# Scan step sizes from one rounded matmul over stacked parts of rows and weights, with the first half of the image loaded first

## The chip, the cores and the metric

The kernel runs as one program on the 8 cores of a Trainium2 chip, two dies of four cores. Each core works on its own part and writes its own output. The metric is the device time of the slowest core in microseconds, and the figure that kernels are compared by is the median over several runs. TensorE's clock has two levels, 1.2 and 2.4 GHz, and the profile gives the granted clock as a share of 2.4 GHz.

Engine names are those of the profile: PE (TensorE) with PEld, its weight loads, DVE (VectorE), ACT (ScalarE), POOL (GpSimd) and SP (SyncE, which issues the loads here).

## The reference

The network has four layers, of which the change touches one part of the last, a selective scan over a 56x56 image of 192 channels in four directions (rows, columns, and both backwards):

```python
x_dbl = jnp.einsum('kcd,bkdl->bkcl', x_proj_w, xs)
dts, Bv, Cv = jnp.split(x_dbl, [R, R + N], axis=2)            # R = 12, N = 4
dt = jnp.einsum('kdr,bkrl->bkdl', dt_proj_w, dts) + dt_proj_b[None, :, :, None]
dt = jax.nn.softplus(dt)
A = -jnp.exp(A_log)
def step(h, inp):
    dt_t, u_t, B_t, C_t = inp
    dA = jnp.exp(dt_t[..., None] * A)
    h = dA * h + dt_t[..., None] * B_t[:, :, None, :] * u_t[..., None]
    return (h, jnp.einsum('bkdn,bkn->bkd', h, C_t))
ys = _selective_scan(xs, dt, A, Bv, Cv) + Ds[None, :, :, None] * xs
```

The line that makes `dt` from 12 rows `dts` and the weights `dt_proj_w` is the step size; the change is in how it is made.

## The kernel before

The stage is the function `scans`. It runs after all other stages but one; `scan_outputs` follows it. Each core writes half of an image (28 of 56 rows), but a scan needs what comes before it, so directions are run over the whole image where they have to be.

The 192 channels are two tiles: tile 0 (u = 0) has 128 channels on 128 partitions, tile 1 (u = 1) has 64 channels, with two of the four states side by side. Positions are cut into chunks of 448 (8 rows or columns of 56). A section is one tile in one direction k; their order is (0,0), (0,2), (0,1), (0,3), (1,2), (1,1), (1,3), (1,0). Directions 0 and 2 go by rows, 1 and 3 by columns ("turned": the rows and columns of the operand are swapped as it is read). Direction 0 stops at the core's half (4 chunks, the last of half size), the others have 7. A unit is one chunk with two states: two units per chunk in tile 0 (units 0 to 49), one in tile 1 (25 units). Unit 0 is the first one, units 0 to 7 are section (0,0), and unit 10 belongs to the second chunk of section (0,2).

Per chunk g, one chain makes the step size:

- `step` on PE (L3775): one float32 matmul of the 48 rows `s_dtt` with the weights `s_wd` into the single bank `s_pd`.
- `parts` and `softened` on ACT (L3873, L3874, L3879, L3881): relu, abs, exp and log of it. In tile 1 the relu is made on DVE (`relu`, L3995).
- `step_size` and `step_input` on POOL (L4014, L4025): the sum of both, and its product with the input `s_xt`.

Per unit j:

- `spread_b` and `spread_c` on PE (L3795, bf16) copy one row of B or C over all partitions, into `s_pb` and `s_pc`.
- `feed` on DVE (L3957): step input times B, in `s_pb`. `scan` on DVE (L3975): two scans. `read` on DVE (L3985, L3987): the states times C.
- `decay` on ACT (L3893): two exponentials. `evacuate` on ACT (L3912) takes the summed output from the bank `s_py`. `column` on ACT (L3861) copies B and C into column order during section (0,0).
- `add` on PE (L3820, L3825 or L3832, float32) sums the states and the part before into `s_py`.

All queues are in order. The order on PE is

```python
for j in range(NJ):
    if j + 1 < NJ:
        spread_b(j + 1)        # waits for scan(j - 1)
    if is_read[j]:
        spread_c(j)            # waits for read(j - 1)
    if j and is_read[j - 1]:
        add(j - 1)             # waits for the evacuation before it
    if j + LEAD + 1 in starting:
        step(starting[j + LEAD + 1])   # LEAD = 4 units ahead
```

so a step of a later chunk stands ahead of `spread_b` of the next unit but one. DVE runs scan(j), feed(j+1), read(j) and, in tile 1, relu of the chunk four units ahead. ACT runs decay(j+2), evacuate(j-2), then `parts` and `softened` of the chunk four units ahead, then `column`.

Of the kernel before, what the change touches and what calls it, by code (L numbers as in the profile page):

```python
# [3615 lines left out]
def scans(nc, xc, dts, bcs, dt_wT, vec, sel, ident, ys):  # L3616
# [4 lines left out]
    with ExitStack() as ctx:  # L3621
# [115 lines left out]
        @block.sync  # L3737
        def _(sp):
            both = ((0, slice(0, ON2), slice(0, ON2)), (1, slice(ON2, N), slice(HN - ON2, HN)))
            sp.dma_start(vecs[:, :], vec).then_inc(par_loaded, 16)  # L3740
            sp.dma_start(idf[:, :], ident).then_inc(par_loaded, 16)
            for i, at, of in both:
                sp.dma_start(dtt[:, at], dts[i, :, of]).then_inc(dts_loaded, 16)
            sp.wait_ge(wd_cleared, 1)
            for k in range(KD):
                rows = slice(RANK * k, RANK * k + RANK)
                sp.dma_start(wd[rows, k, 0:C], dt_wT[k]).then_inc(wd_loaded, 16)
                sp.dma_start(wd[rows, k, C:256], dt_wT[k, :, 128:C]).then_inc(wd_loaded, 16)
            sp.dma_start(selt[:, :], sel).then_inc(bc_loaded, 16)
            for i, at, of in both:  # L3750
                sp.dma_start(xt[0][:, at], xc[C * i:C * i + 128, of]).then_inc(x_loaded[0], 16)
                sp.dma_start(bct[:, at], bcs[i, :, of]).then_inc(bc_loaded, 16)
# [610 lines left out]
```

## Time and profile before

| What | us |
|---|---|
| median of 3 runs (2188.0 to 2192.57) | 2190.63 |
| the profiled execution, its own time | 2186.3 |
| its span, slowest core (core 3) | 2184.5 |
| fastest core | 2161.3 |
| stage `scans` on core 3, about | 1795 to 2130 |
| in it: DVE busy | 288.7 |
| in it: PE busy | 279.4 |
| in it: ACT busy | 214.1 |
| in it: POOL busy | 119.6 |
| the 100 records of L3775 on PE, two per step | 86.7 |

The span is the time from the first to the last instruction of a core, and the profiled execution's own time is 1.8 us more than the slowest one. A float32 matmul has two records in the trace, and a matmul of rounded float32 values (fp32r) has one. A record's time is from start to end of one instruction; as matmuls overlap, the distance between starts is what one costs in a row of them.

### The profile page before, as it was taken

To read this page: it belongs to the slowest core of one execution; us is meant where nothing else is said; L and a number is where in the kernel's file an instruction comes from. 1 tells how busy PE (TensorE), PEld (TensorE's weight loads), DVE (VectorE), ACT (ScalarE), POOL (GpSimd) and SP (SyncE) were. 2 spreads that over 40 slices of the span, in tenths; PEclk is the share of its full clock that TensorE was granted. 3 is DMA by queue.
4 is the path that set the end of the run, shared out by engine and by line. 5 is a ranking of instruction groups with operands and counts; after the bars stand their busy time and mean duration, and the time that the engine had idled before them with its cause. 6 is when DMAs were issued, how large, how long until landed. Compare 5 with 4: busy or idle time off the path is not lost. (4 is left out here: it accounts for less than half of the span.)

```text
span 2184.5 us, 33727 instructions; the slowest of 8 cores (2161.3 to 2184.5 us)
## 1 busy us (share of the span) xinstructions
PE 1773.5 (81%) x13605; PEld 1085.7 (50%) x13605; DVE 1491.4 (68%) x1929; ACT 976.5 (45%) x1618; POOL 533.3 (24%) x412
## 2 busy tenths in 40 slices
PE   0956899999999985999695784978887977887994
PEld 0625677777777764666343552433333322343331
DVE  5439788878887754565443885725884657998782
ACT  1322466666666652233121452235530537666552
POOL 1025244344454300000322222130001003334430
PEclk9977899999999997999697896989998997796577
DMA  8872211121112004320235343110002132000004
GB/s 285 198 183 52 55 27 27 27 63 27 27 30 45 9 13 136 123 77 15 86 106 168 113 130 134 38 63 0 0 13 89 42 99 70 1 1 15 1 1 101
DMA packets 124236, 146.85 MB, mean 67 GB/s; under 512 B 70384, under 2 KB 113244, under 8 KB 123184
## 3 DMA queue, kind: packets, MB, share of 16 engines
q1 hardware_dynamic: 111872, 112.07, 18.8%
q0 software_dynamic: 6304, 21.40, 3.6%
q10 hardware_dynamic: 5904, 11.22, 2.0%
q8 instruction: 108, 1.77, 0.3%
q14 instruction: 48, 0.39, 0.1%
HBM read 89.95 MB, written 54.69 MB: 66 GB/s over the span
## 5 line engine op out<-in xcount | busy, mean ns | idle before, releaser
L94 PE MATMUL b_pc<-b_cuth,b_wdm 128*98 128x392 f32 x1248 | 409.7, 367 | 52.6 <-POOL b_cutl L711 37.3
L711 POOL TENSOR_TENSOR b_cutl<-b_cut,b_cuth 128x868 fp32r<-128x868 f32 x72 | 255.6, 3571 | 344.1 <-ACT b_cuth L913 344.1
L94 PEld LDWEIGHTS b_pc<-b_cuth,b_wdm 128*98 128x98 f32 x1248 | 210.3, 168 | 81.5 <-POOL b_cutl L711 38.4
L94 PE MATMUL b_pc<-b_cutl,b_wdm 128*98 128x392 f32 x624 | 218.0, 349 | 0.0
L961 ACT ACTIVATE b_band<-b_psel 124x392 f32<-124x392 f32 x320 | 141.8, 497 | 71.0 <-PE b_psel L830 66.3
L3975 DVE TENSOR_TENSOR_SCAN s_h<-s_da,s_h,s_pb 128x448 f32<-128x448 f32 (+1 forms) x126 | 135.0, 1118 | 0.5
L4014 POOL TENSOR_TENSOR s_dt<-s_dt,s_dtu 128x448 f32<-128x448 f32 x50 | 56.7, 1133 | 314.8 <-ACT s_dtu L3881 240.9
L938 ACT ACTIVATE b_at<-b_pbt 128x448 bf16<-128x448 bf16 x162 | 79.5, 548 | 74.3 <-PE b_pbt L807 73.9
L830 PE MATMUL b_psel<-b_at,b_sel 128*124 128x196 bf16 x704 | 98.9, 256 | 16.6 <-ACT b_band L961 13.7
L3775 PE MATMUL s_pd<-s_dtt,s_wd 48*128 48x448 f32 x100 | 86.7, 958 | 29.7 <-DMA s_wd<-in_dt_wT 14.6
L94 PEld LDWEIGHTS b_pc<-b_cutl,b_wdm 128*98 128x98 f32 x624 | 106.1, 170 | 5.4
L3957 DVE TENSOR_TENSOR s_pb<-s_dtu,s_pb 128x896 f32<-128x896 f32 (+1 forms) x75 | 80.4, 1071 | 41.0 <-PE s_pb L3795 39.5
L1664 ACT ACTIVATE c_hid<-c_ph,c_vec 128x448 f32<-128x448 f32 x84 | 50.1, 635 | 119.2 <-PE c_ph L94 119.2
L3159 DVE SCALAR_TENSOR_TENSOR j_zc<-j_zt,kept_vec,j_zc 128x896 f32<-128x896 f32 x88 | 91.0, 1105 | 8.1 <-ACT j_zt L3100 8.1
L830 PEld LDWEIGHTS b_psel<-b_at,b_sel 128*124 128x124 bf16 x704 | 74.5, 136 | 42.9 <-ACT b_band L961 30.3
L847 PE MATMUL b_po<-b_band,b_vt 124*32 124x112 f32 x2464 | 93.2, 274 | 0.8 <-issue 0.8
L3893 ACT ACTIVATE s_da<-s_dt,s_vec 128x448 f32<-128x448 f32 (+1 forms) x150 | 89.9, 648 | 4.0 <-POOL s_dt L4014 3.6
L94 PE MATMUL c_ph<-c_xah,c_w 128*128 128x448 f32 (+1 forms) x336 | 83.5, 394 | 4.0 <-DVE c_xal L1675 4.0
L913 ACT ACTIVATE b_cuth<-b_cut 128x868 fp32r<-128x868 f32 x72 | 64.0, 942 | 47.7 <-DVE b_cut L1082 24.8
L847 PEld LDWEIGHTS b_po<-b_band,b_vt 124*32 124x32 f32 x2464 | 70.0, 111 | 24.6 <-issue 23.8
L2678 PE MATMUL e_pc<-e_at,e_diag 128*128 128x448 f32 x144 | 56.3, 554 | 21.0 <-ACT e_at L2706 21.0
L94 PE MATMUL a_ps<-a_xhi,a_wf 128*128 128x448 f32 (+1 forms) x224 | 65.0, 428 | 7.8 <-DVE a_wf L374 7.8
(720 smaller groups left out, 4187.2 us busy)
## 6 DMA issues: line engine op xcount, KB each, us to landing
b_qk<-mid_qkvp SPq DMA_DIRECT2D x48, 240.2 KB
a_seen<-in_x_all SPq DMA_DIRECT2D x6, 1568.0 KB, 12.0
d_vt<-mid_vd SPq DMA_DIRECT2D x60, 96.0 KB
a_x<-in_x SPq DMA_DIRECT2D x7, 672.0 KB, 14.7
c_ain<-mid_att SPq DMA_DIRECT2D x7, 672.0 KB
c_xin<-in_x SPq DMA_DIRECT2D x7, 672.0 KB
d_qs<-mid_qd SPq DMA_DIRECT2D x6, 744.0 KB, 5.3
d_ks<-mid_kd SPq DMA_DIRECT2D x6, 744.0 KB, 7.6
```

What stands on the lines that cost most here:

```text
L94: mm = pe.matmul(dst, rounded(w[a]), rounded(x[b]), start=start and i == 0, stop=stop and i == 2)
L711: p.tensor_tensor(rounded(cut_lo[n % 2][:, c0:c1]), cut[n % 2][:, c0:c1], cut_hi[n % 2][:, c0:c1], ALU.subtract).then_inc(inputs_cut, 1)
L830: mm = pe.matmul(selection(h, x)[0:124, sl, (c - c0) * 196:(c - c0) * 196 + 196], selt[:, sl, c, :], at[:, dp, c, 28 * hf:28 * hf + 28, :] ...
L847: mm = pe.matmul(pO[32 * g:32 * g + 32, 112 * s:112 * s + 112], vt[:, 14 * hf + 4 * s + g + d, 32 * (h % 4):32 * (h % 4) + 32], band_part( ...
L913: a.activation(rounded(cut_hi[n % 2][:, c0:c1]), cut[n % 2][:, c0:c1], ACT.Copy).then_inc(inputs_rounded, 1)
L938: last = a.activation(at[:, dp, :, 8 * q:8 * q + 8, :], bank[:, 448 * dp:448 * dp + 448].rearrange("p (n c i) -> p c n i", c=CL, i=NI), AC ...
L961: a.activation(band_part(h, hf, 2 * dp + sl)[:, c0:c0 + 2, :, :, :, :].rearrange("p c t r a i -> p (c t r a i)"), selection(h, x)[0:124, s ...
L3159: v.scalar_tensor_tensor(dst, src, gw[:, t, k:k + 1], dst, ALU.mult, ALU.add).then_inc(tap_done, 1)
L3775: pe.matmul(img(pD[:, 0, 0:CH]), wd[:, k, 128 * u:128 * u + 128], src, start=True, stop=True).then_inc(step_done, 1)
L3893: last = a.activation(da[j % 4][:, e, 0:n], dt[g % RING][:, 0:n], ACT.Exp, scale=al[:, at:at + 1])
L3957: v.tensor_tensor(b, dtu[g % RING][:, 0:n].rearrange("p (o n) -> p o n", o=1).broadcast_to([128, 2, n]), b, ALU.mult).then_inc(b_used, 1)
L3975: v.tensor_tensor_scan(along(h[j % 4][:, e, 0:n]), along(da[j % 4][:, e, 0:n]), along(pB[j % 2][:, e, 0:n]), state, ALU.mult, ALU.add).the ...
```

## The change

The weights and the rows are each cut in two: the value rounded to fp32r, and the rest that rounding lost. Three parts are stacked on partitions, 32 each: rounded rows with rounded weights, rest of the rows with rounded weights, rounded rows with the rest of the weights. One fp32r matmul over 96 partitions then gives the sum of the three products, in place of a float32 matmul over 48.

- The rows are loaded three times (`replicas`, into `s_raw`), for two sets t: set 0 has directions 0 and 2, set 1 directions 1 and 3. ACT copies them with rounding into `s_dtt` (`hold`), and the middle 32 partitions are overwritten by the rest of the rows, a subtraction: for the first half of set 0 on DVE (two pieces, before the first unit), for the second half of set 0 and for set 1 on POOL (`rest_of_rows`, three pieces of 1568 columns).
- The weights come from the host in their stacked layout, in one load per set in place of eight small ones, and the memset of `s_wd` is gone. ACT rounds them and DVE makes the rest (`rest_of_weights`), set 1 in the middle of section (0,2).
- The first half of the image (rows, B and C, input) is loaded ahead of the second, and the first steps, spreads and inputs wait only for that half.
- The last chunk of direction 0 is worked at half size (224) also in step, ACT and POOL.

```diff
-        wd = sb("s_wd", [NK, KD, 256])
-        dtt = sb("s_dtt", [NK, N])
+        wf = [sb(f"s_wf{i}", [96, 2, 256]) for i in range(2)]
+        wr = [sb(f"s_wr{i}", [96, 2, 256]) for i in range(2)]
+        raw = [sb(f"s_raw{i}", [96, N]) for i in range(2)]
+        dtt = [sb(f"s_dtt{i}", [96, N]) for i in range(2)]
...
+            def replicas(t, i, at, of, loaded):
+                for r in range(3):
+                    sp.dma_start(raw[t][32 * r:32 * r + 32, at], dts[i, 16 * t:16 * t + 32, of]).then_inc(loaded, 16)
...
         def _(pe):
             pe.wait_ge(par_loaded, 32)
-            pe.wait_ge(wd_loaded, 16 * 2 * KD)
-            pe.wait_ge(dts_loaded, 32)
...
-                src = turned(dtt[:, :])[:, 8 * c:8 * c + 8, :] if k % 2 else img(dtt[:, span(c)])
-                pe.matmul(img(pD[:, 0, 0:CH]), wd[:, k, 128 * u:128 * u + 128], src, start=True, stop=True).then_inc(step_done, 1)
+                if g == 0:
+                    pe.wait_ge(w_split, 1)
+                if s == 0:
+                    pe.wait_ge(rows_split, 1 if c == 0 else 2)
+                elif s == 1:
+                    pe.wait_ge(pool_split, 1)
+                elif s == 2:
+                    pe.wait_ge(w_split, 2)
+                    pe.wait_ge(pool_split, 3)
+                n = scan_size(s, c)
+                src = turned(dtt[1][:, :])[:, 8 * c:8 * c + 8, :] if k % 2 else img(dtt[0][:, span(c, n)])
+                pe.matmul(img(pD[:, 0, 0:n]), rounded(wr[k % 2][:, k // 2, 128 * u:128 * u + 128]), rounded(src), start=True, stop=True).then_inc(step_done, 1)
...
+            def hold(t, at, n):
+                if t == 1 and n == 0:
+                    a.wait_ge(dts_loaded[1], 96)
+                a.activation(rounded(dtt[t][:, at]), raw[t][:, at], ACT.Copy).then_inc(rows_rounded, 1)
...
+            a.wait_ge(wd_loaded[0], 16)
+            a.activation(rounded(wr[0][:, :, :]), wf[0][:, :, :], ACT.Copy).then_inc(w_rounded, 1)
+            a.wait_ge(near_loaded, 48)
+            hold(0, span(0), 0)
+            hold(0, slice(CH, ON2), 1)
             parts(0)
             softened(0)
...
+                if j == 1:
+                    a.wait_ge(dts_loaded[0], 48)
+                    hold(0, slice(ON2, N), 2)
+                if j == start[1]:
+                    hold(1, slice(0, ON2), 0)
+                if j == start[1] + 2:
+                    hold(1, slice(ON2, N), 1)
+                if j == start[1] + 4:
+                    a.wait_ge(wd_loaded[1], 16)
+                    a.activation(rounded(wr[1][:, :, :]), wf[1][:, :, :], ACT.Copy).then_inc(w_rounded, 1)
                 if j + 2 < NJ:
                     decay(j + 2)
...
         def _(v):
-            v.memset(wd[:, :, :], 0.0).then_inc(wd_cleared, 1)
+            def rest_of_weights(t):
+                low = slice(64, 96)
+                v.wait_ge(w_rounded, t + 1)
+                v.tensor_tensor(rounded(wr[t][low, :, :]), wf[t][low, :, :], wr[t][low, :, :], ALU.subtract).then_inc(w_split, 1)
...
+            rest_of_weights(0)
+            rest_of_rows(span(0), 0)
+            rest_of_rows(slice(CH, ON2), 1)
             feed(0)
             for j in range(NJ):
                 scan(j)
+                if j == start[1] + 6:
+                    rest_of_weights(1)
...
+            def rest_of_rows(t, at, n, g):
+                mid = slice(32, 64)
+                p.wait_ge(rows_rounded, n)
+                p.wait_ge(dtu_ready, g + 1)
+                p.tensor_tensor(rounded(dtt[t][mid, at]), raw[t][mid, at], dtt[t][mid, at], ALU.subtract).then_inc(pool_split, 1)
+                p.wait_ge(pool_split, n - 2)
             for g in range(len(chunks)):
                 step_size(g)
                 step_input(g)
+                if g == 1:
+                    rest_of_rows(0, slice(ON2, N), 3, g)
+                if g == CHUNKS[0]:
+                    rest_of_rows(1, slice(0, ON2), 4, g)
+                if g == CHUNKS[0] + 2:
+                    rest_of_rows(1, slice(ON2, N), 5, g)
```

On SP, at the head of the stage, these loads stand in a row before (`s_vec` and `s_idf` are constants, `s_dtt` the rows, `s_wd` the weights; the last two rows come four times, and then B and C's selector, the input `s_xt` and B and C in `s_bct`, whole):

```order
L3740 DMA s_vec<-in_scan_vec 128x40
L3741 DMA s_idf<-in_ident 128x128
L3743 DMA s_dtt<-mid_dts 48x1568 x2
L3747 DMA s_wd<-in_dt_wT 12x192
L3748 DMA s_wd<-in_dt_wT 12x64
```

At the same place in the changed kernel (`s_wf` are the stacked weights, `s_raw` the three copies of the rows):

```order
L3748 DMA s_vec<-in_scan_vec 128x40
L3749 DMA s_idf<-in_ident 128x128
L3756 DMA s_wf<-in_dt_wT 96x512
L3753 DMA s_raw<-mid_dts 32x1568 x3
L3758 DMA s_sel<-in_bc_sel 96x32
L3759 DMA s_bct<-mid_bcs 96x1568
L3760 DMA s_xt<-mid_xc 128x1568
L3753 DMA s_raw<-mid_dts 32x1568 x3
```

The first half of everything that unit 0 needs stands in front, with one load of weights, and the second half of the rows follows only then.

On POOL, from the chain of chunk 1 on (`s_dt` written by `step_size`, `s_dtu` by `step_input`), before:

```order
L4014 TENSOR_TENSOR s_dt1<-s_dt1,s_dtu1 128x448
L4025 TENSOR_TENSOR s_dtu1<-s_dt1,s_xt0 128x448
L4014 TENSOR_TENSOR s_dt2<-s_dt2,s_dtu2 128x448
L4025 TENSOR_TENSOR s_dtu2<-s_dt2,s_xt0 128x448
L4014 TENSOR_TENSOR s_dt3<-s_dt3,s_dtu3 128x448
```

and in the changed kernel:

```order
L4078 TENSOR_TENSOR s_dt1<-s_dt1,s_dtu1 128x448
L4095 TENSOR_TENSOR s_dtu1<-s_dt1,s_xt0 128x448
L4102 TENSOR_TENSOR s_dtt0<-s_raw0,s_dtt0 32x1568
L4078 TENSOR_TENSOR s_dt2<-s_dt2,s_dtu2 128x448
L4095 TENSOR_TENSOR s_dtu2<-s_dt2,s_xt0 128x448
L4078 TENSOR_TENSOR s_dt3<-s_dt3,s_dtu3 128x224
L4095 TENSOR_TENSOR s_dtu3<-s_dt3,s_xt0 128x224
L4078 TENSOR_TENSOR s_dt4<-s_dt4,s_dtu4 128x448
L4095 TENSOR_TENSOR s_dtu4<-s_dt4,s_xt0 128x448
L4102 TENSOR_TENSOR s_dtt1<-s_raw1,s_dtt1 32x1568
L4078 TENSOR_TENSOR s_dt5<-s_dt5,s_dtu5 128x448
L4095 TENSOR_TENSOR s_dtu5<-s_dt5,s_xt0 128x448
```

Two of the three subtractions of 1568 columns are seen here (`s_dtt0`, `s_dtt1`): each stands between two chunks, ahead of the `step_size` of chunks 2 and 5. The third stands behind chunk 6.

On ACT, at the end of section (0,0) and the start of (0,2) (`s_bcc` is a column copy, `s_da` a decay, `s_yrow0` an evacuation), before:

```order
L3893 ACTIVATE s_da1<-s_dt4,s_vec 128x448 x2
L3912 ACTIVATE s_yrow0<-s_py 128x448
L3861 ACTIVATE s_bcc<-s_bct 96x448
L3893 ACTIVATE s_da2<-s_dt5,s_vec 128x448 x2
L3873 ACTIVATE s_dt0<-s_pd,s_vec 128x448
L3874 ACTIVATE s_dtu0<-s_pd,s_vec 128x448
L3879 ACTIVATE s_dtu0<-s_dtu0 128x448
L3881 ACTIVATE s_dtu0<-s_dtu0 128x448
L3893 ACTIVATE s_da3<-s_dt5,s_vec 128x448 x2
L3912 ACTIVATE s_yrow0<-s_py 128x224
L3893 ACTIVATE s_da0<-s_dt0,s_vec 128x448 x2
```

and in the changed kernel:

```order
L3946 ACTIVATE s_yrow0<-s_py 128x448
L3894 ACTIVATE s_bcc<-s_bct 96x448
L3889 ACTIVATE s_dtt1<-s_raw1 96x1568
L3927 ACTIVATE s_da2<-s_dt5,s_vec 128x448 x2
L3907 ACTIVATE s_dt0<-s_pd,s_vec 128x448
L3908 ACTIVATE s_dtu0<-s_pd,s_vec 128x448
L3913 ACTIVATE s_dtu0<-s_dtu0 128x448
L3915 ACTIVATE s_dtu0<-s_dtu0 128x448
L3927 ACTIVATE s_da3<-s_dt5,s_vec 128x448 x2
L3946 ACTIVATE s_yrow0<-s_py 128x224
L3889 ACTIVATE s_dtt1<-s_raw1 96x1568
L3927 ACTIVATE s_da0<-s_dt0,s_vec 128x448 x2
```

Two rounding copies of 1568 columns (`s_dtt1<-s_raw1`) have come in. The first stands right ahead of the decay of unit 10 (`s_da2<-s_dt5`), which needs the step size of chunk 5, and that stands on POOL behind the subtraction that waits for this copy.

## Rows read from the trace of the kernel before

**Rows 1.** spans of the cores, and the mean granted clock (1 is 2.4 GHz).

```profile
core 3: 2184.5 us, clock 0.884
...
core 4: 2182.6 us, clock 0.897
```

**Rows 2.** groups by line, DVE, core 3, 1994:2130: busy, mean ns | idle, releasers.

```profile
L3957 DVE TENSOR_TENSOR s_pb<-s_dtu,s_pb 128x896 f32<-128x896 f32 (+1 forms) x26 | 27.9, 1073 | 24.3 <-PE s_pb L3795 22.8 <-POOL s_dtu L4025 1.5
```

**Rows 3.** the same view and stretch on core 4.

```profile
L3957 DVE TENSOR_TENSOR s_pb<-s_dtu,s_pb 128x896 f32<-128x896 f32 (+1 forms) x27 | 29.0, 1073 | 18.3 <-PE s_pb L3795 16.9 <-POOL s_dtu L4025 1.4
```

**Rows 4.** timeline, core 3, one column-order unit of tile 1: start us, us.

```profile
2061.53 0.95 PE L3795 MATMUL s_pb<-s_bcc,s_sel 96*64 96x448 bf16 x4
...
2062.60 1.10 DVE L3957 TENSOR_TENSOR s_pb<-s_dtu,s_pb 128x896 f32<-128x896 f32 x1 [1.30 <-PE s_pb L3795]
...
2065.22 1.99 PE L3775 MATMUL s_pd<-s_dtt,s_wd 48*128 48x448 f32 x2
...
2067.14 0.96 PE L3795 MATMUL s_pb<-s_bcc,s_sel 96*64 96x448 bf16 x4
```

**Rows 5.** timeline of DVE, row-order units of tile 1.

```profile
2038.30 1.09 DVE L3957 TENSOR_TENSOR s_pb<-s_dtu,s_pb 128x896 f32<-128x896 f32 x1 [1.96 <-PE s_pb L3795]
...
2045.03 1.10 DVE L3957 TENSOR_TENSOR s_pb<-s_dtu,s_pb 128x896 f32<-128x896 f32 x1 [2.07 <-PE s_pb L3795]
```

**Rows 6.** timeline of PE: a step read in row order, one in column order.

```profile
1832.77 1.02 PE L3775 MATMUL s_pd<-s_dtt,s_wd 48*128 48x448 f32 x2
...
1879.65 1.89 PE L3775 MATMUL s_pd<-s_dtt,s_wd 48*128 48x448 f32 x2
```

**Rows 7.** line L94, rounded matmuls of an earlier stage: duration ns min/median/max.

```profile
L94 PE MATMUL c_ph<-c_xah,c_w x336: 357/364/740, 861.3 to 1037.9; 128*128 128x448 f32 x84, 64*128 64x448 f32 x84
```

**Rows 8.** timeline: first step, its input on POOL, feeds of units 0 and 10.

```profile
1804.22 1.83 PE L3775 MATMUL s_pd<-s_dtt,s_wd 48*128 48x448 f32 x2 [14.60 <-DMA s_wd<-in_dt_wT]
...
1809.76 1.13 POOL L4025 TENSOR_TENSOR s_dtu<-s_dt,s_xt 128x448 f32<-128x448 f32 x1
...
1811.88 1.09 DVE L3957 TENSOR_TENSOR s_pb<-s_dtu,s_pb 128x896 f32<-128x896 f32 x1 [12.27 <-PE s_pb L3795]
...
1851.76 1.07 DVE L3957 TENSOR_TENSOR s_pb<-s_dtu,s_pb 128x896 f32<-128x896 f32 x1
```

**Rows 9.** one stretch: busy us (and instructions) by engine, PEclk, DMA share, GB/s.

```profile
1797.00:1801.20 4.20, 0.00 (x0) 0.00 (x0) 0.95 (x5) 0.22 (x1) 0.00 (x0) 0.50 0.94 167
```

**Rows 10.** one line's DMAs (the two loads of s_dtt, L3743).

```profile
DMA to landing us min/median/max: 4.4/5.0/5.7
```

**Rows 11.** timeline of ACT at the last units of section 0.

```profile
1845.45 0.53 ACT L3912 ACTIVATE s_yrow<-s_py 128x448 f32<-128x448 f32 x1
...
1845.87 1.02 ACT L3861 ACTIVATE s_bcc<-s_bct 96x448 bf16<-96x448 bf16 x1
...
1846.79 1.22 ACT L3893 ACTIVATE s_da<-s_dt,s_vec 128x448 f32<-128x448 f32 x2
...
1848.12 0.64 ACT L3873 ACTIVATE s_dt<-s_pd,s_vec 128x448 f32<-128x448 f32 x1
...
1850.40 1.22 ACT L3893 ACTIVATE s_da<-s_dt,s_vec 128x448 f32<-128x448 f32 x2
```

**Rows 12.** lines L711 and L4014 on POOL: duration ns min/median/max.

```profile
L711 POOL TENSOR_TENSOR b_cutl<-b_cut,b_cuth x72: 2017/2796/9807, 166.6 to 750.8; 128x868 fp32r<-128x868 f32 x60, 128x899 fp32r<-128x899 f32 x12
...
L4014 POOL TENSOR_TENSOR s_dt<-s_dt,s_dtu x50: 1125/1132/1145, 1808.6 to 2114.8; 128x448 f32<-128x448 f32 x50
```

**Rows 13.** lines L286 and L1675 of earlier stages, columns as rows 7.

```profile
L286 ACT ACTIVATE a_xhi<-a_x x7: 1311/1324/1328, 41.3 to 116.0; 128x1344 fp32r<-128x1344 f32 x7
...
L1675 DVE TENSOR_TENSOR c_hidl<-c_hid,c_hidh x42: 624/626/628, 868.3 to 1039.4; 128x448 fp32r<-128x448 f32 x42
```

**Rows 14.** stretches of section 1, columns as in rows 9.

```profile
1860.00:1870.00 10.00, 5.21 (x12) 1.43 (x13) 9.82 (x11) 7.41 (x13) 4.54 (x4) 0.50 0.00 1
...
1880.00:1890.00 10.00, 9.47 (x24) 2.94 (x23) 10.00 (x11) 5.47 (x10) 2.51 (x2) 1.00 0.00 0
```

More of the change, by code:

```diff
@@ L3651, in scans @@
         pD = pt("s_pd")
-        wd_cleared = sem("s_wd_cleared")
-        wd_loaded = sem("s_wd_loaded")
+        wd_loaded = [sem(f"s_wd_loaded{i}") for i in range(2)]
+        w_rounded = sem("s_w_rounded")
+        w_split = sem("s_w_split")
         par_loaded = sem("s_par_loaded")
-        dts_loaded = sem("s_dts_loaded")
+        near_loaded = sem("s_near_loaded")
+        dts_loaded = [sem(f"s_dts_loaded{i}") for i in range(2)]
+        rows_rounded = sem("s_rows_rounded")
+        rows_split = sem("s_rows_split")
+        pool_split = sem("s_pool_split")
+        bc_near = sem("s_bc_near")
         bc_loaded = sem("s_bc_loaded")
+        x_near = sem("s_x_near")
         x_loaded = [sem(f"s_x_loaded{i}") for i in range(2)]
@@ L3741, in _ @@
             sp.dma_start(idf[:, :], ident).then_inc(par_loaded, 16)
-            for i, at, of in both:
[L3743 to L3752, printed above, removed]
+            def replicas(t, i, at, of, loaded):
+                for r in range(3):
+                    sp.dma_start(raw[t][32 * r:32 * r + 32, at], dts[i, 16 * t:16 * t + 32, of]).then_inc(loaded, 16)
+            (_, top_at, top_of), (_, low_at, low_of) = both
+            sp.dma_start(wf[0][:, :, :], dt_wT[0]).then_inc(wd_loaded[0], 16)
+            replicas(0, 0, top_at, top_of, near_loaded)
+            sp.dma_start(selt[:, :], sel).then_inc(bc_near, 16)
+            sp.dma_start(bct[:, top_at], bcs[0, :, top_of]).then_inc(bc_near, 16)
+            sp.dma_start(xt[0][:, top_at], xc[0:128, top_of]).then_inc(x_near, 16)
+            replicas(0, 1, low_at, low_of, dts_loaded[0])
+            sp.dma_start(bct[:, low_at], bcs[1, :, low_of]).then_inc(bc_loaded, 16)
+            sp.dma_start(xt[0][:, low_at], xc[C:C + 128, low_of]).then_inc(x_loaded[0], 16)
+            sp.dma_start(wf[1][:, :, :], dt_wT[1]).then_inc(wd_loaded[1], 16)
+            for i, at, of in both:
+                replicas(1, i, at, of, dts_loaded[1])
             for i, at, of in both:
@@ L3781, in spread @@
                 if j == 0 and e == 0:
-                    pe.wait_ge(bc_loaded, 48)
+                    pe.wait_ge(bc_near, 32)
+                if j == start[1] and e == 0:
+                    pe.wait_ge(bc_loaded, 16)
                 if by_column(s) and j == start[s]:
@@ L3871, in parts @@
                 a.wait_ge(step_done, g + 1)
+                n = scan_size(s, c)
                 if g < VECTOR_FROM:
-                    a.activation(dt[g % RING][:, :], pD[:, 0, 0:CH], ACT.Relu, bias=db[:, u, k:k + 1])
-                a.activation(dtu[g % RING][:, :], pD[:, 0, 0:CH], ACT.Abs, bias=db[:, u, k:k + 1]).then_inc(step_evac, 1)
+                    a.activation(dt[g % RING][:, 0:n], pD[:, 0, 0:n], ACT.Relu, bias=db[:, u, k:k + 1])
+                a.activation(dtu[g % RING][:, 0:n], pD[:, 0, 0:n], ACT.Abs, bias=db[:, u, k:k + 1]).then_inc(step_evac, 1)
             def softened(g):
-                e = dtu[g % RING][:, :]
+                e = dtu[g % RING][:, 0:scan_size(*chunks[g])]
                 a.wait_ge(step_evac, g + 1)
@@ L4009, in step_size @@
             def step_size(g):
-                at = dt[g % RING][:, :]
+                n = scan_size(*chunks[g])
+                at = dt[g % RING][:, 0:n]
                 p.wait_ge(log_taken, g + 1)
@@ L4019, in step_input @@
                 p.wait_ge(dt_ready, g + 1)
-                p.wait_ge(x_loaded[u], 32 * (u + 1))
+                if s == 0:
+                    p.wait_ge(x_near, 16)
+                elif u == 0:
+                    p.wait_ge(x_loaded[0], 16)
+                else:
+                    p.wait_ge(x_loaded[1], 64)
                 if k % 2:
@@ L4231, in bc_selector, with step_weights @@
     return np.tile(np.eye(NBC, dtype=mybir.dt.np(BF16)), (3, 1))
+def step_weights(w):
+    import numpy as np
+    laid = np.zeros((2, 3, 32, 2, 256), w.dtype)
+    for k in range(KD):
+        row = 8 * (k % 2) + RANK * (k // 2)
+        laid[k % 2, :, row:row + RANK, k // 2] = np.concatenate([w[k].T, w[k, 128:].T], axis=1)
+    return laid.reshape(2, 96, 2, 256)
 def network(nc, a, s, out):
```

24 lines of the change are left out of this document (16 added, 8 removed).

## The prediction, made before the changed kernel ran

> **What bounds the kernel now.** The slowest of the cores is core 3, and the next that matters here is core 4 [rows 1]. The times below are those of the profiled execution on these two. The stage runs on core 3 from about 1795 us to 2130 us of its span, and DVE is the engine with most to do in it, so I asked first what DVE waits for. There are two such places.
>
> At the start, `feed` of unit 0 runs at 1811.88 us, after 12.27 us without work on DVE, because the first step waits 14.60 us for the last of the eight weight loads and what follows is one long chain [rows 8]. From about 1850 us to 1994 us DVE is busy almost without a gap (9.82 and 10.00 of 10 us in two stretches [rows 14]), and `feed` of unit 10 at 1851.76 us starts with no idle time before it [rows 8], so that unit is a good post to measure by. From 1994 us on, in tile 1, DVE waits again: 24.3 us in all on core 3, nearly all for `spread_b` on PE [rows 2], and 18.3 us on core 4 [rows 3]. Two of the waits are put down to POOL (1.5 us and 1.4 us); since the chunk concerned had left POOL units before, I count them as waits for PE too.
>
> Why PE is late there is seen in one unit in column order. PE starts `spread_b` at 2061.53 us and the next one at 2067.14 us, 5.61 us later, and the step takes the last 1.92 us of it (2065.22 to 2067.14). DVE starts its `feed` 1.30 us late, so its own work in a unit is 5.61 - 1.30 = 4.31 us [rows 4]. In row order, where `add` is longer, the unit is 6.73 us with 2.07 us of waiting, so DVE's own work is 4.66 us [rows 5]. In tile 1 the step on PE is the thing that stands between `spread_b` and the DVE.
>
> **The step.** A float32 step takes 1.02 us read in row order at 2.4 GHz, 1.89 us read in column order [rows 6], and 1.83 us to 1.99 us at 1.2 GHz [rows 4, 8]. A rounded matmul of as many columns in row order takes 0.36 us in the median and at most 0.74 us [rows 7]. No row shows a rounded matmul read in column order. Its bounds are 0.36 us (reading in columns costs nothing more) and 1.99 us (the reading sets the time, whatever the type). I scale: 1.89 x 0.36 / 1.02 = 0.67 us, and take 0.65 us.
>
> A column-order unit then costs PE 5.61 - 1.92 + 0.65 = 4.34 us against 4.31 us on DVE: level, and the wait is gone but for some hundredths. In a row-order unit PE is left with 6.73 - 1.89 + 0.65 = 5.49 us against 4.66 us, 0.83 us too much, in the two or three units of section (1,2) whose output is kept at full size. Some of that is absorbed, because PE runs ahead in the units before, and on core 4 most of these units ran at the higher clock. I leave 1.5 us of waiting for them. The last section (1,0) has neither a step nor a relu any more; now it has no wait, but if PE comes into it at 1.2 GHz it can lose 1 us a unit. I leave 1 us. So of 24.3 us core 3 wins 21.8 us, and of 18.3 us core 4 wins 15.8 us.
>
> **The start.** The 20 KB and 64 KB of constants, 196 KB of stacked weights and three times 200 KB of rows are 882 KB before the first step can be fed. Loads of this kind moved 167 GB/s between 1797 us and 1801.2 us [rows 9], which gives 5.3 us; the rows before landed 4.4 us to 5.7 us after their issue [rows 10]. From 1797 us plus 5.3 us plus half a microsecond for landing, the rows are there at 1802.8 us. On ACT 1344 columns are rounded in 1.32 us, and on DVE 448 columns subtracted in 0.63 us [rows 13]. The rounding of 448 columns (0.6 us), the subtraction (0.6 us) and a step at 1.2 GHz (0.6 us) give 1804.6 us as the end of the first step, where it is 1804.22 + 1.83 = 1806.05 us now. That the first ten units keep this gain must be shown, because the order of the work changes behind it.
>
> **The new work on ACT and POOL.** ACT gets three copies of 1568 columns, 1.32 x 1568/1344 = 1.54 us each, the first at unit 1, the others at units 8 and 10; POOL three subtractions of 1568 columns. POOL's nearest row is a subtraction with the same rounded output: 868 columns in 2.02 us at best, 2.80 us in the median, 9.81 us at worst [rows 12]. By the best, 1568 columns take 3.64 us; by the median 5.1 us; by the worst 17 us. I take the best, because POOL's sum in this very stage takes 1.125 us to 1.145 us in all 50 cases for 448 columns [rows 12], so nothing disturbs POOL here. The skill's page "SBUF — State Buffer", section "Who interferes with whom", names as the disturber a DVE instruction with two SBUF inputs; the stage's steady DVE work reads one operand from PSUM, and the narrow spread of the 50 rows agrees.
>
> Behind POOL's subtraction stands the `step_size` of the next chunk, behind that on ACT the `decay`, and behind that, on the same queue, the evacuation for which `add` waits on PE. So I add up ACT from 1804.6 us to unit 10. Start to start, `parts` and `softened` are 2.28 us, an evacuation 0.42 us, a column copy 0.92 us, a pair of exponentials at most 1.33 us [rows 11], say 1.25 us. Five chunks (11.4) and the half one (1.4), eight decays (10.0) and two half ones (1.7), seven columns (6.4), three evacuations (1.3) and two copies (3.1) are 35.3 us. ACT also waits for POOL: twice 1.2 us for the first two chunks (the sum takes 1.13 us), and 3.64 + 1.2 - 2.15 = 2.7 us for the third, whose `step_size` stands behind the first subtraction while ACT has a decay and a column to do. Together 40.4 us: the copy at unit 8 ends at 1845.0 us. Then follow the second subtraction (3.64 us), the sum and the product of chunk 5 (1.2 us each), and `feed` of unit 10 can start at 1851.1 us. Now it starts at 1851.76 us. **The gain at the start is used up by unit 10**: 0.7 us is left, and `rest_of_weights` on DVE takes 0.6 us of that back in section (0,2), where DVE has no gap. I count the sum as nothing. If the loads run faster or some waits overlap it is 3 us better; if POOL takes 5.1 us the two subtractions ahead of unit 10 cost 2.9 us and the third, behind chunk 6, up to 1.5 us more.
>
> The memset and the eight small loads that go lie ahead of that chain, and the 1804.6 us is without them. The second half's loads go while the first units run and have 10 us or more before they are read. The half-size chunk saves ACT and POOL under 1 us each, which is in the sum. In tile 0 from unit 10 on the shorter step gives nothing, since DVE has no gap there.
>
> **The sum.** Core 3: 2184.5 - 21.8 = 2162.7 us. Core 4: 2182.6 - 15.8 = 2166.8 us, and it is now the slowest. The span falls by 17.7 us, and with it the profiled time of 2186.3 us to 2168.6 us. The runs' median lies 4.3 us above that execution, so by the median the time is 2190.6 - 17.7 = **2173 us**. Faster or slower is said of more than 0.2% (4.4 us), about what this kernel's runs can tell from no change.
>
> **Rivals.**
>
> *The column-order reading sets the step's time.* Then 14 of the 25 steps of tile 1 stay at 1.9 us, and the gain is about 11/25 of the waits: core 3 at 2184.5 - 10.7 = 2173.8 us, core 4 at 2182.6 - 8.1 = 2174.5 us, by the median 2181 us. For it speaks that column order nearly doubles the float32 step at 2.4 GHz [rows 6]; against it that one rounded pass reads less often than the float32 one.
>
> *PE's clock falls.* With the step shortened PE has less to do in tile 0. In section (0,2) PE was busy 5.2 of 10 us and had 1.2 GHz in one stretch, busy 9.5 of 10 us and had 2.4 GHz in the next [rows 14]. If it stayed at 1.2 GHz in all of some 20 units in row order with output, each would lose about the 0.83 us found above, 16 us in all, and the time would be 2189 us: no change. Against it: a PE that is late is busy, and it was busy when the clock rose. The skill's page "TensorE: Matmul & The Clock Gate", section "What's actually happening", says that the low clock is the default and activity lifts it, which speaks against any change that takes work from PE; by that rule the time would be this rival's.
>
> *POOL is held up (the slower side).* The subtractions take as long as the worst row, 17 us. The first two pass on all of it, the third most: 3 x 13.4 = 40 us, less the 17.7 us won, gives 2213 us. It decides from 17.7/3 = 5.9 us more each, 9.5 us per subtraction. Against it is the narrow spread of POOL's sum.
>
> **Chances.** The forecast, with misses of some microseconds in the start and the leftover waits: 0.70, 2165 to 2181 us. Column reading: 0.10. Clock: 0.12. POOL: 0.08. The range from 2165 us to 2188 us takes in the first two and the edge of the third. Faster 0.80 (the first two), no change 0.12, slower 0.08.
>
> **What would show it.** Steps on PE with one record of 0.4 us to 0.7 us each; `feed` in tile 1 without idle time before it except in section (1,2), and DVE's waits from there on down from 18 to 24 us to about 3 us; the first `feed` some 2 us earlier in the stage but that of unit 10 as late as before, with ACT's decay of unit 10 waiting for POOL; POOL's subtractions of 3.6 us. I would be wrong if the rounded column-order step took over 1.2 us, if a subtraction took over 5 us, or if the granted clock stood at 0.5 through the row-order units of tile 0.

## The result and the profile after

The changed kernel takes 2170.47 us (median), the kernel before beside it 2192.57 us: a ratio of 0.9897 [0.988, 0.9915], 1.0% faster. Predicted were 2173 us, and a range of 2165 to 2188 us. A median here is over all executions of a kernel, but a ratio leaves out those in which the cores of one die ran at a lower granted clock and the time was some per cent longer, so ratios are the figures to compare.

Spans differ by up to 20 us between cores because earlier stages do. So the stage by itself is measured here: from the issue of its first load, `s_vec`, to the issue of the next stage's first load, `h_yin`, on each core. Before, that is 334.6 to 335.0 us on seven cores and 341.9 us on core 3; now it is 315.9 to 317.4 us on all eight. The step, of which there are 50 with one record each (line, duration ns min/median/max, core 3):

```profile
L3796 PE MATMUL s_pd<-s_dtt,s_wr x50: 341/700/907, 1814.7 to 2097.1; 96*128 96x448 f32 x48, 96*128 96x224 f32 x2
```

DVE's `feed` in tile 1, core 3 and then core 4, the view of [rows 2, 3]:

```profile
L4015 DVE TENSOR_TENSOR s_pb<-s_dtu,s_pb 128x896 f32<-128x896 f32 (+1 forms) x26 | 27.4, 1054 | 0.5 <-PE s_pb L3818 0.5
...
L4015 DVE TENSOR_TENSOR s_pb<-s_dtu,s_pb 128x896 f32<-128x896 f32 (+1 forms) x26 | 27.5, 1058 | 0.8 <-PE s_pb L3818 0.8
```

Of 24.3 us and 18.3 us of waiting, 0.5 us and 0.8 us are left. Who waits now is seen in two column-order units, the timeline that answers to [rows 4]:

```profile
2059.41 0.59 PE L3796 MATMUL s_pd<-s_dtt,s_wr 96*128 96x448 f32 x1 [1.64 <-DVE s_dt L4053]
...
2061.27 1.07 DVE L4015 TENSOR_TENSOR s_pb<-s_dtu,s_pb 128x896 f32<-128x896 f32 x1
...
2063.60 0.71 PE L3796 MATMUL s_pd<-s_dtt,s_wr 96*128 96x448 f32 x1 [1.20 <-DVE s_dt L4053]
...
2065.47 1.07 DVE L4015 TENSOR_TENSOR s_pb<-s_dtu,s_pb 128x896 f32<-128x896 f32 x1
...
2067.93 0.74 PE L3796 MATMUL s_pd<-s_dtt,s_wr 96*128 96x448 f32 x1
```

PE's step waits for DVE's relu, and `feed` follows at DVE's own 4.20 us (2061.27 to 2065.47). The unit that PE runs at 1.2 GHz (granted clock 0.50) lasts 4.33 us on PE (2063.60 to 2067.93, no wait at its end); in the one at 2.4 GHz (granted clock 1.00) that ends at 2059.41 us PE has 1.64 us to spare.

The start, core 3 (answers to [rows 8]; `s_vec` is issued 10.8 us later in this execution than before, so times count from there):

```profile
1806.33 0.36 SPq L3748 DMA_DIRECT2D s_vec<-in_scan_vec  x1
...
1813.30 1.60 ACT L3889 ACTIVATE s_dtt<-s_raw 96x448 fp32r<-96x448 f32 x2 [2.20 <-DMA s_raw<-mid_dts]
...
1814.67 0.71 PE L3796 MATMUL s_pd<-s_dtt,s_wr 96*128 96x448 f32 x1 [14.21 <-DVE s_dtt L3997]
...
1820.25 1.10 DVE L4015 TENSOR_TENSOR s_pb<-s_dtu,s_pb 128x896 f32<-128x896 f32 x1 [3.99 <-POOL s_dtu L4095]
```

And what comes behind it, as far as unit 10:

```profile
1829.90 3.51 POOL L4102 TENSOR_TENSOR s_dtt<-s_raw,s_dtt 32x1568 fp32r<-32x1568 f32 x1 [3.79 <-ACT s_dtt L3889]
...
1834.71 1.23 ACT L3927 ACTIVATE s_da<-s_dt,s_vec 128x448 f32<-128x448 f32 x2 [2.83 <-POOL s_dt L4078]
...
1839.97 3.18 PE L3843 MATMUL s_py<-s_prod,s_idf 128*128 128x448 f32 x4 [5.10 <-ACT s_yrow L3946]
...
1842.44 0.91 PE L3796 MATMUL s_pd<-s_dtt,s_wr 96*128 96x448 f32 x1
...
1843.39 0.63 ACT L3907 ACTIVATE s_dt<-s_pd,s_vec 128x448 f32<-128x448 f32 x1 [1.80 <-PE s_pd L3796]
...
1843.85 1.10 DVE L4015 TENSOR_TENSOR s_pb<-s_dtu,s_pb 128x896 f32<-128x896 f32 x1 [3.42 <-PE s_pb L3818]
...
1855.60 1.50 ACT L3889 ACTIVATE s_dtt<-s_raw 96x1568 fp32r<-96x1568 f32 x1
...
1857.18 3.48 POOL L4102 TENSOR_TENSOR s_dtt<-s_raw,s_dtt 32x1568 fp32r<-32x1568 f32 x1 [9.00 <-ACT s_dtt L3889]
...
1861.96 1.23 ACT L3927 ACTIVATE s_da<-s_dt,s_vec 128x448 f32<-128x448 f32 x2 [4.86 <-POOL s_dt L4078]
...
1863.10 1.10 DVE L4015 TENSOR_TENSOR s_pb<-s_dtu,s_pb 128x896 f32<-128x896 f32 x1 [3.31 <-POOL s_dtu L4095]
```

Twice the same chain: POOL's subtraction keeps the next chunk's sum waiting, ACT's decay waits for the sum (2.83 us, 4.86 us), and what stands behind the decay on ACT is late for PE. The first feed is 2.4 us earlier in the stage than before, that of unit 10 is 0.5 us later. Core 3 had the earliest first feed of all cores before; in the mean of the eight the first feed is 3.6 us earlier and that of unit 10 0.9 us later.

A table of `feed` starts on core 3, in us after the issue of `s_vec`, holds the whole account (unit 48 is the last chunk of tile 0, unit 74 the last of all), with the experiments' kernels; the last column is the stage over the eight cores.

| kernel | unit 0 | unit 10 | unit 48 | unit 74 | 48 to 74 | stage, mean (range) |
|---|---|---|---|---|---|---|
| before | 16.38 | 56.26 | 194.44 | 329.18 | 134.7 | 335.7 (334.6-341.9) |
| before, second profile | 18.66 | 56.68 | 195.66 | 323.50 | 127.8 | 335.5 (334.6-337.8) |
| changed | 13.95 | 56.80 | 196.01 | 304.88 | 108.9 | 317.1 (315.9-317.4) |
| float32 step (E11) | 14.61 | 59.50 | 200.16 | 322.58 | 122.4 | 335.2 (333.9-336.4) |
| POOL later (E2) | 13.30 | 49.86 | 189.04 | 297.91 | 108.9 | 310.5 (310.3-310.9) |
| whole image first (E3) | 16.41 | 59.50 | 198.70 | 307.64 | 108.9 | 320.1 (318.0-322.0) |
| POOL twice (E4) | 13.57 | 63.48 | 204.22 | 312.40 | 108.2 | 325.5 (324.3-328.2) |
| step twice (E6) | 13.81 | 57.65 | 196.96 | 306.91 | 110.0 | 319.1 (317.7-321.3) |
| first chunk first (E8) | 12.58 | 48.90 | 188.08 | 296.26 | 108.2 | 308.9 (307.4-310.5) |

### The profile page after: what moved, and what is told of

Same layout as the page of the kernel before. It is cut to its first block and busy times, and to the rows that moved or that the text cites. A ratio compares the mean times of both kernels' runs of the same rounds, so it can differ in the third digit from the quotient of the medians.

```text
span 2168.7 us, 33675 instructions; the slowest of 8 cores (2149.2 to 2168.7 us)
## 1 busy us (share of the span) xinstructions
PE 1705.2 (79%) x13555; PEld 1071.5 (49%) x13555; DVE 1489.5 (69%) x1932; ACT 980.5 (45%) x1625; POOL 544.1 (25%) x415
## 5 line engine op out<-in xcount | busy, mean ns | idle before, releaser
L94 PE MATMUL b_pc<-b_cuth,b_wdm 128*98 128x392 f32 x1248 | 407.9, 365 | 55.8 <-POOL b_cutl L711 40.0
L711 POOL TENSOR_TENSOR b_cutl<-b_cut,b_cuth 128x868 fp32r<-128x868 f32 x72 | 257.3, 3596 | 339.7 <-ACT b_cuth L913 339.7
L94 PEld LDWEIGHTS b_pc<-b_cuth,b_wdm 128*98 128x98 f32 x1248 | 208.7, 167 | 84.3 <-POOL b_cutl L711 41.1
L94 PE MATMUL b_pc<-b_cutl,b_wdm 128*98 128x392 f32 x624 | 216.9, 348 | 0.0
L4078 POOL TENSOR_TENSOR s_dt<-s_dt,s_dtu 128x448 f32<-128x448 f32 (+1 forms) x50 | 55.7, 1115 | 269.5 <-ACT s_dtu L3915 219.8
L94 PEld LDWEIGHTS b_pc<-b_cutl,b_wdm 128*98 128x98 f32 x624 | 105.5, 169 | 5.4
L3927 ACT ACTIVATE s_da<-s_dt,s_vec 128x448 f32<-128x448 f32 (+1 forms) x150 | 89.7, 646 | 12.5 <-POOL s_dt L4078 11.9
L94 PE MATMUL c_ph<-c_xah,c_w 128*128 128x448 f32 (+1 forms) x336 | 83.4, 393 | 4.0 <-DVE c_xal L1675 4.0
L3796 PE MATMUL s_pd<-s_dtt,s_wr 96*128 96x448 f32 (+1 forms) x50 | 34.0, 679 | 54.5 <-DVE s_dt L4053 23.8
L94 PE MATMUL a_ps<-a_xhi,a_wf 128*128 128x448 f32 (+1 forms) x224 | 65.9, 435 | 7.8 <-DVE a_wf L374 7.8
```

Source lines behind the costliest of these rows:

```text
L94: mm = pe.matmul(dst, rounded(w[a]), rounded(x[b]), start=start and i == 0, stop=stop and i == 2)
L711: p.tensor_tensor(rounded(cut_lo[n % 2][:, c0:c1]), cut[n % 2][:, c0:c1], cut_hi[n % 2][:, c0:c1], ALU.subtract).then_inc(inputs_cut, 1)
L3927: last = a.activation(da[j % 4][:, e, 0:n], dt[g % RING][:, 0:n], ACT.Exp, scale=al[:, at:at + 1])
```

## The experiments

In time, each is given as the ratio to the kernel before on its chip; the stage in the table tells more, as earlier stages don't disturb it.

**E1 and E11, the step back in float32.**

```diff
-pe.matmul(..., rounded(wr[k % 2][:, k // 2, ...]), rounded(src), ...)
+pe.matmul(..., wr[k % 2][:, k // 2, ...], src, ...)
```

> The changed kernel with the step's matmul alone put back to float32 (operands not taken as rounded); loads, copies, subtractions and order stay. My theory (the shorter step on PE is the whole gain, and it is won in tile 1): steps take 1.0 to 2.0 us again, DVE waits for PE in tile 1 by 18 to 25 us, and the kernel takes 2186 to 2196 us, within 0.5% of the kernel before. Rival (the new loads and order bring the gain, the step was hidden): steps are long again but the time stays at 2168 to 2173 us.

Measured: 2190.89 us, ratio 0.9976 [0.995, 1.0002]; the gain is gone. The stage is read from a second profile:

> The changed kernel with the float32 step once more, for a profile without disturbance on either die. Theory: its stage is 334 to 337 us on all eight cores, feed of unit 10 some 3 us later than in the changed kernel, tile 1 (unit 49 to unit 74) 115 to 119 us. Rival (its tile 1 varies with the clock as the kernel before does): some cores at 340 us or more.

Its stage is 335.2 us in the mean, `feed` of unit 10 is 2.7 us later than in the changed kernel. `feed` in tile 1 on core 3:

```profile
L4015 DVE TENSOR_TENSOR s_pb<-s_dtu,s_pb 128x896 f32<-128x896 f32 (+1 forms) x26 | 27.8, 1070 | 12.5 <-PE s_pb L3818 12.5
```

The total is as the theory has it, the account within it is not. My 18 to 25 us of waiting in tile 1 are 12.5 us on core 3, and on core 4 tile 1 took 120.5 us from unit 49 to 74, over the 119 us that I allowed. Instead tile 0 is 4.15 us longer than in the changed kernel at unit 48 (2.7 us of it by unit 10): the step is also a link of the chain at the start. So the rounded step is worth 17.7 us at unit 74, 13.5 us in tile 1 and 4.2 us in tile 0. Beside the kernel before (second profile) the rest of the change, with the old step, costs 4.5 us by unit 48, and gets 5.4 us back in tile 1. The latter goes with PE's clock (one stretch each, unit 49 to 74 on core 3, columns as in [rows 9]; first the kernel before):

```profile
1993.20:2115.90 122.70, 106.42 (x366) 39.86 (x364) 105.84 (x120) 77.98 (x137) 55.14 (x46) 0.75 0.02 7
```

```profile
2002.90:2120.30 117.40, 99.94 (x364) 37.45 (x363) 105.67 (x121) 77.33 (x137) 54.23 (x46) 0.82 0.02 8
```

Nearly as many matmuls, a granted clock of 0.82 for 0.75, and PE busy for 6.5 us less. Why more of this stretch is granted 2.4 GHz there is not shown.

**E2 and E7, POOL's first two subtractions one chunk later.**

```diff
-if g == 1:
+if g == 2:
     rest_of_rows(0, slice(ON2, N), 3, g)
-if g == CHUNKS[0]:
+if g == CHUNKS[0] + 1:
     rest_of_rows(1, slice(0, ON2), 4, g)
```

> The changed kernel with POOL's first two row subtractions each one chunk later in POOL's order, so that the sum which ACT's decay waits for stands ahead of them. My theory (the start's gain is used up by unit 10 because the sum of the next chunk stands behind the subtraction): ACT's waits of 2.83 us and 4.86 us for POOL ahead of units 5 and 10 go, feed of unit 10 comes 4 to 7 us earlier after the stage's first load, and the stage and the kernel are shorter by the same, 2163 to 2167 us against 2170.5 us. Rival (ACT's sum of work, not POOL, sets units 1 to 10): unit 10 is under 1.5 us earlier and the time is the same within 0.1%.

Measured: 2175.7 us, ratio 0.9888 [0.9846, 0.9929], too wide to tell it from the changed kernel, so the 2163 to 2167 us are not shown. The profile tells more. On ACT and DVE of core 3:

```profile
1822.09 1.50 ACT L3889 ACTIVATE s_dtt<-s_raw 96x1568 fp32r<-96x1568 f32 x1
...
1834.22 0.63 ACT L3907 ACTIVATE s_dt<-s_pd,s_vec 128x448 f32<-128x448 f32 x1 [1.83 <-PE s_pd L3796]
...
1846.45 1.49 ACT L3889 ACTIVATE s_dtt<-s_raw 96x1568 fp32r<-96x1568 f32 x1
...
1850.56 1.07 DVE L4015 TENSOR_TENSOR s_pb<-s_dtu,s_pb 128x896 f32<-128x896 f32 x1
```

ACT has no wait for POOL there any more, `feed` of unit 10 (1850.56, no idle time) is 6.9 us earlier in the stage, and the stage is 6.6 us shorter in the mean. On one chip with the changed kernel:

> The changed kernel, nothing edited, so that the runs beside it are compared with it on one chip. All theories: the stage, from the issue of its first load to the issue of the next stage's first load, takes 317 us on every core as in the first profile; the time is 1% under that of the kernel before.

> The kernel with POOL's first two row subtractions one chunk later, once more, for its time on the same chip as the changed kernel: the stage 310.4 us as before, the time 5 to 8 us (0.3%) under that of the changed kernel unedited.

Measured: the changed kernel 2171.35 us, ratio 0.9894 [0.9878, 0.9909], stage 317.2 us; POOL later 2166.12 us, ratio 0.9868 [0.985, 0.9886], stage 310.5 us. The intervals overlap slightly; the stage is the better evidence, 6.7 us, the size expected.

**E3, both image halves ahead of the first step.**

```diff
 replicas(0, 0, top_at, top_of, near_loaded)
+replicas(0, 1, low_at, low_of, dts_loaded[0])
 ...
 a.wait_ge(near_loaded, 48)
+a.wait_ge(dts_loaded[0], 48)
```

> The changed kernel with the rows of both image halves loaded, and waited for, before the first step; the rounded step stays. My theory (from the first step to unit 10 everything is one chain): the first step is later by 600 KB at 167 GB/s, 3.6 us, the feeds of units 0 and 10 move by the same, and the stage is 3 to 4.5 us longer: 2173 to 2176 us. Rival (the first load's time is hidden, since POOL and ACT wait later for other things): feed of unit 0 moves but that of unit 10 moves by under 1 us, and the time stays within 0.1% of 2170.5 us.

Measured: 2175.65 us, ratio 0.9901 [0.9867, 0.9934], which decides nothing; feeds of units 0, 10 and 74 are later by 2.5, 2.7 and 2.8 us and the stage by 3.0 us. The wait passes through to the end, as the theory has it; it is smaller than the 3.6 us since the loads are faster than the 167 GB/s of [rows 9] on which I worked it out: in E2's execution they moved 229 GB/s from 1802 to 1804 us on core 3, and by that 600 KB take 2.6 us.

**E4, each subtraction of POOL twice.**

```diff
+p.tensor_tensor(rounded(spare[mid, at]), raw[t][mid, at], dtt[t][mid, at], ALU.subtract)
 p.tensor_tensor(rounded(dtt[t][mid, at]), raw[t][mid, at], dtt[t][mid, at], ALU.subtract)
```

> The changed kernel with each of POOL's three row subtractions done twice (the first time into a spare tile), 3.5 us more each; it is the rival 'POOL is held up' at a known price. My theory (the first two pass on all of their time, the third, whose next sum has already been made, little): unit 10 comes 6 to 7.5 us later, the stage is 6 to 8 us longer, 2176.5 to 2178.5 us. As the prediction put the rival (the third passes on most as well): 9 to 10.5 us longer, 2179.5 to 2181 us. If POOL is off the path: within 0.1% of 2170.5 us.

Measured: 2180.91 us, ratio 0.9917 [0.9893, 0.9942], which does not separate the theory from the rival. The lines, ACT's two waits, and DVE's at unit 14:

```profile
L4103 POOL TENSOR_TENSOR s_spare<-s_raw,s_dtt 32x1568 fp32r<-32x1568 f32 x3 | 10.5, 3497 | 13.2 <-ACT s_dtt L3890 13.2
L4104 POOL TENSOR_TENSOR s_dtt<-s_raw,s_dtt 32x1568 fp32r<-32x1568 f32 x3 | 10.4, 3482 | 0.0
```

```profile
1835.18 1.23 ACT L3928 ACTIVATE s_da<-s_dt,s_vec 128x448 f32<-128x448 f32 x2 [6.27 <-POOL s_dt L4079]
...
1866.04 1.23 ACT L3928 ACTIVATE s_da<-s_dt,s_vec 128x448 f32<-128x448 f32 x2 [8.30 <-POOL s_dt L4079]
...
1881.77 1.10 DVE L4016 TENSOR_TENSOR s_pb<-s_dtu,s_pb 128x896 f32<-128x896 f32 x1 [1.41 <-POOL s_dtu L4096]
```

Each of ACT's waits grew by 3.44 us, nearly all of the added time, and unit 10 is 6.7 us later. The third subtraction passes on a part: `feed` of unit 14, whose chunk comes next behind it on POOL, waits 1.41 us for POOL, and at unit 48 the kernel is 8.2 us behind the changed one. Tile 1 gives 0.7 us back on core 3. The stage is 7.2 to 7.6 us longer on six cores (11 us on two, where the rest is not explained). So the first two subtractions pass on nearly all of their added time and the third less than half, where my rival had it pass on most. Done once, the third costs nothing that shows: from unit 12 to 14 DVE takes 6.53 us in the changed kernel and in the one before.

**E6, the step's matmul twice.**

```diff
+pe.matmul(img(pD[:, 0, 0:n]), rounded(wr...), rounded(src), start=True, stop=True)
 pe.matmul(img(pD[:, 0, 0:n]), rounded(wr...), rounded(src), start=True, stop=True).then_inc(step_done, 1)
```

> The changed kernel with every step's matmul issued twice in a row (same operands, same result), 0.35 to 0.75 us more on PE for each of the 50 steps. My theory (in tile 1 it is DVE that sets the time now, with PE waiting for it by 1 to 2 us a unit): the stage grows by 0 to 3 us only, 317 to 320 us, with the few new waits at the start, where the step is in the chain, and in row-order units. Rival (PE and DVE are level, as the prediction's 4.34 us against 4.31 us has it): each of the 25 steps of tile 1 passes on 0.6 us, the stage grows by 10 to 15 us.

Measured: 2176.54 us, ratio 0.9916 [0.99, 0.9933]; the stage is 2.0 us longer in the mean, and on core 3 tile 1 is 1.1 us longer. `feed` in tile 1 on core 3, and the second matmul of all 50:

```profile
L4016 DVE TENSOR_TENSOR s_pb<-s_dtu,s_pb 128x896 f32<-128x896 f32 (+1 forms) x26 | 27.6, 1062 | 1.0 <-PE s_pb L3819 0.3
...
L3797 PE MATMUL s_pd<-s_dtt,s_wr 96*128 96x448 f32 (+1 forms) x50 | 26.3, 526 | 0.0
```

The 22 second matmuls between units 49 and 74 are 11.0 us on core 3 and cost 1.1 us there: DVE sets the pace. How much room PE has at a given clock this run does not show, since the granted clock rose with the doubling, from 0.74 to 0.83, and PE's busy time in that stretch stayed at 83 us. In the changed kernel PE is busy for 83.0 of these 104.7 us.

**E8, the first chunk's rows and x alone first, on top of E2.**

```diff
+replicas(0, 0, span(0), span(0), near_loaded[0])
 ...
+sp.dma_start(xt[0][:, span(0)], xc[0:128, span(0)]).then_inc(x_near[0], 16)
+replicas(0, 0, slice(CH, ON2), slice(CH, ON2), near_loaded[1])
 ...
 hold(0, span(0), 0)
-hold(0, slice(CH, ON2), 1)
 parts(0)
 softened(0)
+a.wait_ge(near_loaded[1], 48)
+hold(0, slice(CH, ON2), 1)
```

> POOL's first two subtractions one chunk later, and also the rows and x of the first chunk alone loaded first (the rest of the near half right behind), the rounding of the rest behind the first chunk's logarithm on ACT. My theory (with POOL's block gone nothing behind unit 10 swallows what the start gains; the loads are at 230 GB/s there): the first step comes 2 us earlier after the stage's first load, and so do the feeds of units 0 and 10; the stage takes 307.5 to 309 us. Rival (ACT or the later loads set units 1 to 10): feed of unit 0 is earlier but the stage stays at 310 to 311 us.

Measured: 2163.78 us, ratio 0.9865 [0.9849, 0.9881], the lowest here, with an interval that overlaps E7's; the stage is 1.6 us shorter than E2's in the mean (308.9 us, as the theory has it), but 310.0 to 310.5 us on three cores, as the rival has it. The first step comes 1.9 us earlier in the stage than E2's (5.82 us on core 3 for 7.73 us), `feed` of unit 0 only 0.7 us and that of unit 10 1.0 us. What took the rest stands on DVE:

```profile
1813.58 1.87 DVE L4000 TENSOR_TENSOR s_dtt<-s_raw,s_dtt 32x1120 fp32r<-32x1120 f32 x1 [5.00 <-ACT s_dtt L3891]
...
1815.48 1.09 DVE L4018 TENSOR_TENSOR s_pb<-s_dtu,s_pb 128x896 f32<-128x896 f32 x1
```

POOL's product for unit 0 ends at 1813.13 + 1.14 = 1814.27 us, but the subtraction of the remaining rows stands ahead of `feed` on DVE until 1815.45 us.

**E9 and E10, the kernel before twice more**, with a profile each.

> The kernel before, unedited, for a second profile. The timed runs fell by 22 to 24 us and the mean over the cores by 23 us, but the stage by 17.4 us on seven cores of the profiles and 24.6 us on the eighth. Theory (PE, at a clock that changes from execution to execution, set the time of tile 1 before, and the first profile caught seven cores in the shorter case): the stage takes 335 to 345 us here, with several cores at 338 us or more, and the mean stage is 339 to 342 us. Rival (the other 5 us lie outside the stage): 334.5 to 335.5 us on nearly all cores again.

> The kernel before, unedited, a third profile, for the spread of the stage over executions; theory and rival as for the second profile.

Measured: 334.5 to 335.1 us on 13 of 16 cores, 337.3, 337.8 and 344.6 us on the others; mean 335.5 and 336.1 us. My theory falls and the rival stands: the kernel before is 335 us on most cores in every profile, with one or two longer. The stage accounts for 335.8 - 317.1 = 18.7 us of 22 to 24 us. What comes behind the stage is about 1.8 us shorter in the profiles (45.8 us for 44.0 us, mean span less mean start and stage). The remaining 2 to 3 us no profile here shows, and they stay open.

## Why the prediction came out, step by step

**The step: right in size, by luck in the scaling.** Estimated 0.65 us. Column-order steps of tile 1 take 0.59 us at 2.4 GHz and 0.71 to 0.74 us at 1.2 GHz, so the rival that the column reading sets the time is out. The scaling took 0.36 us in row order and float32's factor of 1.85 for column order; in tile 1 they are 0.44 us and 1.3, and the two misses cancel.

**Tile 1: right in its cause, too small in size.** Predicted were 21.8 us and 15.8 us won on cores 3 and 4; from unit 49 to 74 they are 24.9 us and 17.8 us. The term that was mis-sized is the 2.5 us left for waits: 0.5 and 0.8 us are left. A term that was not in the sum is DVE itself, which is busy for some 2 us less in that stretch (106.1 to 104.2 us on core 3, 105.9 to 104.2 us on core 4); why is not shown. PE's 4.34 us for a column unit was right (4.33 us), but only for units at 1.2 GHz; the level balance of 4.34 us against 4.31 us took a PE that is at 1.2 GHz throughout, and I had carried that from core 3's worst stretch. At 2.4 GHz PE has 1.64 us to spare, and makes up for slow units.

**The start: right in its cause, wrong by 1.3 us in the sum.** The rows landed 7.0 us after the stage's first load (7.3 predicted), the first step ended at 9.05 us (9.1), the first feed was 2.4 us earlier (2), POOL's subtraction took 3.5 us (3.64), the rounding 1.50 us (1.54), and ACT's wait for the third chunk 2.83 us (2.7). From the first step's end to the end of the copy at unit 8 the chain took 41.7 us, however, where I had 40.4 us. The failed step is ACT's sum: it left out that ACT then waits 1.80 us for PE, whose step stands behind an `add` that waits for an evacuation that ACT is late with. The rest to `feed` of unit 10 took 6.0 us (6.1 predicted). So unit 10 is 0.5 us later than before, not 0.7 us earlier. With the 0.68 us of `rest_of_weights`, and some tenths more, core 3 is 1.6 us later at unit 48, where I had counted nothing. E2 and E4 show that it is POOL's subtraction that takes the gain: moved by one chunk the first two make ACT wait no longer, and doubled they add 3.44 us each to its waits.

**The sum: right by cancelling errors.** Core 4's stage fell by 17.4 us, where the prediction had 15.8 us: 2.0 us more in tile 1, about 0.6 us less in tile 0, and 0.2 us gained elsewhere. Core 3's fell by 24.6 us (21.8 us predicted). That core 4 would now be the slowest did not come: its span of 2149.2 us is the shortest of the profile and core 3's of 2168.7 us the longest, because the stage now takes the same time on nearly all cores and earlier stages decide. The time by the median fell by 22.1 us, not 17.7 us; 2 to 3 us of that have no explanation here.

**The rivals.** POOL was not held up: all three subtractions take 3.48 to 3.51 us. The clock fell in tile 0, from 0.85 to 0.82 between about units 13 and 48 of core 3, but took no time there, because DVE sets the pace: both kernels need 4.07 us from unit to unit where row-order output is full, and 3.60 us in column order. Doubling the step lifts the granted clock in tile 0 to 0.89 and in tile 1 from 0.77 to 0.83 (core 4). The Trainium skill's page "TensorE: Matmul & The Clock Gate", section "What's actually happening", has activity release the low clock, and that agrees; but E11 and the kernel before both have a float32 step in tile 1, and 0.82 against 0.75, so the step alone doesn't decide it. The rival's mistake was to price a slower PE as if PE were what is waited for.

## What to carry to other kernels

Price a shortened operation at each clock that its engine shows, not at the worst one; a unit with slack can pay for the next one without. A piece of work put on an idle engine isn't free by that engine's share of busy time: what counts is whether something that is due sooner stands behind it in the same queue, and here moving it by one place was worth 6.7 us. Measure a stage from its first load to the next stage's first load on each core: that told kernels apart where whole times could not.

## What the hardware showed that was not expected

DVE's subtraction of 1120 columns, both operands in SBUF, takes 1.32 us in the changed kernel, and 1.87 us (core 3) and 2.02 us (core 4) in E8, where it begins while POOL multiplies two SBUF operands; POOL's product takes 1.13 to 1.14 us as ever. The Trainium skill's page "SBUF — State Buffer", section "Who interferes with whom", has a DVE instruction with two SBUF inputs contend with a POOL instruction that reads SBUF, and the one issued later wait for the other; that agrees, since DVE's began 0.3 to 0.5 us behind POOL's.

Column order costs a rounded step little: 0.59 us where the shortest row-order steps of tile 1 take 0.44 us (core 4), 1.3 times; in float32 it was 1.89 us for 1.02 us [rows 6].
